# Chained products of a chunked delta rule in three column groups of 32 columns

## The chip, the cores and the metric

The kernel runs on one core of a Trainium2 chip. The metric is the device time of one execution in microseconds, the median of several runs. A profile is one further execution, recorded by the hardware profiler. Engines: PE is TensorE (matmul), PEld its weight load, DVE is VectorE, ACT is ScalarE, POOL is GpSimd, SP is SyncE, which issues DMAs here.

## The reference, cut to what matters

The whole program is a two-layer network (a delta-rule mixer, a mixture of experts, a deformable convolution, a second mixture). The change lies in the first mixer, a delta rule over chunks of 16 tokens. There are B = 8 images, 12 heads of dimension 16 and 256 tokens, so 16 chunks:

```python
def step(S, inp):
    qi, ki, vi, bi = inp
    kk = jnp.einsum('bhid,bhjd->bhij', ki, ki)
    T = eye + jnp.where(strict, bi[..., :, None] * kk, 0.0)
    rhs = bi[..., None] * (vi - jnp.einsum('bhcd,bhde->bhce', ki, S))
    U = jax.scipy.linalg.solve_triangular(T, rhs, lower=True)
    qk = jnp.einsum('bhid,bhjd->bhij', qi, ki)
    O = jnp.einsum('bhcd,bhde->bhce', qi, S) + jnp.einsum('bhij,bhje->bhie', jnp.where(incl, qk, 0.0), U)
    S_new = S + jnp.einsum('bhcd,bhce->bhde', ki, U)
    return (S_new, O)
```

All of it is float32. A float32 matmul shows in the trace as two passes, each a weight load and a matmul.

## The kernel before, in words

The 96 (image, head) pairs are held as G = 16 groups of HPH = 6 heads: 6 heads x 16 are the 96 partitions (HC). Group g is one half of one image's heads. A small 16x16 product of six heads at once is one 96x96 matmul whose standing operand is block-diagonal. DVE makes these block-diagonal operands with `spread` (line 390, its instruction is line 393): a broadcast of the 16 columns over six blocks, times a mask.

Stages follow each other behind barriers of all engines: projection, norm, `delta_blocks`, `delta_solve`, `delta_scan`, `delta_out`.

`delta_blocks` (from line 398) makes, for each chunk n and group g, the products of the beta-scaled keys (`bKd`, standing) with keys, queries and an identity (`kq`, 48 columns moving). The matmul (line 465) moves 96 columns all the same: 48 of its own and 48 of the group behind it, whose results are overwritten by the next matmul; a seventeenth group of zeros ends the tile. Per chunk, ACT fills kq (`stage`, line 444), PE multiplies 16 groups, ACT copies LT (line 450) and nbK (line 451) out of PSUM, and DVE makes nM with `mask` (line 425) after the next chunk's spread. bKd, kq and pK are double buffered by the parity of n. SP meanwhile issues 60 small DMAs that lay out V.

`delta_scan` (from line 531) walks over the 16 chunks. Its chain per chunk is: pR = K S on PE; rn = pR - V on DVE (line 580); pU = T rn on PE; U = copy of pU on ACT (line 632); pD = nbK U on PE; S = S + pD on DVE (line 590). Each product is done in two halves of HG = 8 groups (a = 0, 1). All three are made by `product` (line 650, matmul line 652), which moves 96 columns, 16 of its own and 80 of the five groups behind. Beside the chain, DVE spreads the next chunk's keys (`keys`) and T (`solved`) and makes two half-wide operands (`paired`, line 563, for prQ and prM), ACT makes the third block-diagonal operand bdN (`blocks`, line 615, six instructions) and two masked copies each of S and U (`parted`, line 608). The output product (`out`, line 668) of chunk n - 1 runs on PE after pD of chunk n; it multiplies 96 rows by 32 columns into four groups of 32 PSUM partitions. DVE's order in a step is rn, rn, keys(n + 1), prQ, prM, S, S, solved(n + 1). PE's is pR, pU, pD, out(n - 1). `later_steps` (line 62) writes steps 0, 1, 2 and 15 out and loops over pairs of the others.

Of the kernel before, what the change touches and what calls it, by code (L numbers as in the profile page):

```python
# [25 lines left out]
HC = 96  # L26
NH, HD = 12, 16
HPH = HC // HD
G = B * 2
CH = 16  # L30
# [15 lines left out]
def bcast(ap, axis, n):  # L46

    shape = list(ap.shape)
    return ap.unsqueeze(axis).to_broadcast(shape[:axis] + [n] + shape[axis:])


def steps(eng, n, step):


    step(0, 0)
    with eng.Fori(0, n // 2 - 1) as c:
        step(2 * c + 1, 1)
        step(2 * c + 2, 0)
    step(n - 1, 1)
# [13 lines left out]
def since(eng, sem, value):  # L73

    if not (isinstance(value, int) and value <= 0):
        eng.wait_ge(sem, value)


def exists(i, n):

    return not (isinstance(i, int) and i >= n)
# [236 lines left out]
def values_in_chunks(sp, d, n0, n1):  # L318

    for n in range(n0, n1):  # L320
        t, row = divmod(n * CH, P)
        for h in range(HPH):
            src = d["Vt"][row:row + CH, t, :].rearrange("p (g c) -> p g c", g=G)[:, :, h * HD:(h + 1) * HD]
            sp.dma_start(d["V"][h * CH:(h + 1) * CH, n, :, :], src).then_inc(d["s_v"], 16)
# [65 lines left out]
def spread(eng, k, out, src, g0, g1):  # L390

    n = g1 - g0
    return eng.tensor_tensor(out[:, g0:g1, :].rearrange("p g (h i) -> p g h i", h=HPH),  # L393
                             bcast(src, 2, HPH),
                             bcast(k["bd"][:].rearrange("p (h i) -> p h i", h=HPH), 1, n), ALU.mult)


def delta_blocks(nc, io, k, d):

    H8 = G // 2  # L400
    with ExitStack() as ctx:
        p = Pool(nc, ctx, "db")
        bKd = [p.sb(f"bKd{x}", [HC, G, HC]) for x in range(2)]
        kq = [p.sb(f"kq{x}", [HC, G + 1, 3 * CH]) for x in range(2)]
        flat = [x[:].rearrange("p g i -> p (g i)") for x in kq]
        pK = [p.ps(f"pK{x}", [HC, 2, 512]) for x in range(2)]
        pA = [x[:, :, 0:H8 * 3 * CH].rearrange("p a (g i) -> p a g i", g=H8) for x in pK]
        s_vd, s_kq, s_mm, s_lt, s_nm, s_nk, s_st = p.sems("vd kq mm lt nm nk st")
        block = ctx.enter_context(nc.Block())

        def grouped(buf, n):
            return buf[:, ds(n, 1), :, :].rearrange("p n (a g) i -> p (n a) g i", a=2)

        def keys(n, g0, g1):
            return d["bK"][:, ds(n, 1), g0:g1, :].rearrange("p n g i -> p (n g) i")

        @block.sync
        def _(sp):
            values_in_chunks(sp, d, VFIRST, NCH)

        @block.vector
        def _(v):
            def mask(n, x):
                v.wait_ge(s_nk, n + 1)
                v.tensor_tensor(grouped(d["nM"], n), pA[x][:, :, :, CH:2 * CH],
                                bcast(bcast(k["nincl"][:], 1, H8), 1, 2), ALU.mult).then_inc(s_nm, 1)

            def step(n, x):
                since(v, s_mm, n - 1)
                spread(v, k, bKd[x], keys(n, 0, G), 0, G).then_inc(s_vd, 1)  # L430
                if not (isinstance(n, int) and n == 0):
                    mask(n - 1, 1 - x)

            for x in range(2):
                v.tensor_copy(kq[x][:, 0:G, 2 * CH:3 * CH], bcast(k["stack"][:], 1, G)).then_inc(s_st, 1)
                v.memset(kq[x][:, G:G + 1, :], 0.0).then_inc(s_st, 1)
            steps(v, NCH, step)
            mask(NCH - 1, (NCH - 1) % 2)

        @block.scalar  # L440
        def _(act):
            def stage(n, x):
                since(act, s_mm, n - 1)
                nc.scalar.copy(kq[x][:, 0:G, 0:2 * CH], d["KQ"][:, ds(n, 1), :, :, :].rearrange("p n g a i -> p (n g) (a i)")).then_inc(s_kq, 1)

            def step(n, x):
                if exists(n + 1, NCH):
                    stage(n + 1, 1 - x)
                act.wait_ge(s_mm, n + 1)
                nc.scalar.copy(grouped(d["LT"], n), pA[x][:, :, :, 0:CH]).then_inc(s_lt, 1)  # L450
                nc.scalar.mul(grouped(d["nbK"], n), pA[x][:, :, :, 2 * CH:3 * CH], -1.0).then_inc(s_nk, 1)

            stage(0, 0)
            steps(act, NCH, step)

        @block.tensor
        def _(pe):
            def step(n, x):
                pe.wait_ge(s_vd, n + 1)
                pe.wait_ge(s_kq, n + 1)  # L460
                since(pe, s_nk, n - 1)
                since(pe, s_nm, n - 1)
                for g in range(G):
                    at = (g % H8) * 3 * CH
                    last = pe.matmul(pK[x][:, g // H8, at:at + HC], bKd[x][:, g, :], flat[x][:, g * 3 * CH:g * 3 * CH + HC],  # L465
                                     start=True, stop=True)
                last.then_inc(s_mm, 1)

            pe.wait_ge(s_st, 4)
            steps(pe, NCH, step)  # L470


# [58 lines left out]
def delta_scan(nc, io, k, d):  # L531


    HG = G // 2
    GW = HG + HPH - 1
    PAIRS = HPH // 2
    with ExitStack() as ctx:
        p = Pool(nc, ctx, "dc")
        bdK, bdT, bdN = ([p.sb(f"{y}d{x}", [HC, G, HC]) for x in range(2)] for y in ("K", "T", "nbK"))
        prQ, prM = ([p.sb(f"{y}p{x}", [HC, G, PAIRS * CH]) for x in range(2)] for y in ("Q", "nM"))  # L540
        S = [p.sb(f"S{x}", [HC, 2, GW, HD]) for x in range(2)]
        rn = p.sb("rn", [HC, 2, GW, HD])
        U = p.sb("U", [HC, 2, GW, HD])
        S2 = [p.sb(f"S2{x}", [HC, G, 2, HD]) for x in range(2)]
        U2 = [p.sb(f"U2{x}", [HC, G, 2, HD]) for x in range(2)]
        pR = [p.ps(f"pR{a}", [HC, GW, HD]) for a in range(2)]
        pU = [p.ps(f"pU{a}", [HC, GW, HD]) for a in range(2)]
        pD = [p.ps(f"pD{a}", [HC, GW, HD]) for a in range(2)]
        pO = [p.ps(f"pO{x}", [P, 4, PAIRS * CH]) for x in range(2)]
# [92 lines left out]
            later_steps(act, NCH, step)  # L642
            result(NCH - 1, (NCH - 1) % 2)

        def wide(tile, a, g):
            return tile[:, a, g:g + HPH, :].rearrange("p g i -> p (g i)")

        @block.tensor
        def _(pe):
            def product(out, blocks, tile, a, sem):  # L650
                for g in range(HG):
                    last = pe.matmul(out[:, g:g + HPH, :].rearrange("p g i -> p (g i)"),  # L652
                                     blocks[:, a * HG + g, :], wide(tile, a, g), start=True, stop=True)
                last.then_inc(sem, 1)

            def out(n, x, a):

                if a == 0:
                    pe.wait_ge(s_q, n + 1)
                    pe.wait_ge(s_m, n + 1)  # L660
                    pe.wait_ge(s_s2, 2 * n + 2)
                    pe.wait_ge(s_u2, 2 * n + 2)
                    since(pe, s_oc, n - 1)
                for h in range(2):
                    for part, (parted, moving) in enumerate(((S2, prQ), (U2, prM))):
                        for j in range(4):
                            g = a * HG + 2 * j + h
                            last = pe.matmul(pO[x][32 * j:32 * j + 32, 2 * a + h, :], parted[x][:, g, :, :].rearrange("p q i -> p (q i)"),
                                             moving[x][:, g, :], start=part == 0, stop=part == 1)
                if a == 1:  # L670
                    last.then_inc(s_o, 1)

            def step(n, x):
                pe.wait_ge(s_k, n + 1)
                for a in range(2):
                    pe.wait_ge(s_s, 2 * n + a + 1)
                    product(pR[a], bdK[x], S[x], a, s_r)
                pe.wait_ge(s_t, n + 1)
                for a in range(2):
                    pe.wait_ge(s_rn, 2 * n + a + 1)  # L680
                    product(pU[a], bdT[x], rn, a, s_u)
                pe.wait_ge(s_n, n + 1)
                for a in range(2):
                    pe.wait_ge(s_uc, 2 * n + a + 1)
                    product(pD[a], bdN[x], U, a, s_dl)
                if not (isinstance(n, int) and n == 0):
                    for a in range(2):
                        out(n - 1, 1 - x, a)

            pe.wait_ge(s_tail, 3)  # L690
            later_steps(pe, NCH, step)
            for a in range(2):
                out(NCH - 1, (NCH - 1) % 2, a)
# [1435 lines left out]
```

## Time and profile before

| | us |
|---|---|
| median of 3 runs | 1371.89 (1371.36 to 1372.28) |
| the profiled execution, its own time | 1377.39 |
| its span in the profile | 1375.7 |
| matmuls of delta_blocks, first to last start | 107.7 to 158.8 |
| matmuls of delta_scan, first to last start | 212.2 to 363.3 |

The profiled execution is 5.5 us longer than the median; its span runs from the first to the last instruction. PE's weight load overlaps its matmuls, and the ends of matmuls are modelled, so starts are the better guide. The granted clock is a share of TensorE's 2.4 GHz; its two levels are 2.4 and 1.2 GHz.

### The profile page before, as it was taken

Reading aid. Unit: us, or ns where it says so; the run is one execution under the profiler, and the core shown is the slowest. Engines: PE = TensorE matmul, PEld = TensorE weight load, DVE = VectorE, ACT = ScalarE, POOL = GpSimd, SP = SyncE. Lnnn points to the kernel's source line nnn. Section 1 sums busy time; section 2 is a strip of 40 time slices with the busy share of each in tenths; the row PEclk is TensorE's granted clock in tenths of the full one; section 3 lists DMA queues with packets and bytes.
Section 4 is the critical chain, followed back from the end, with each engine's and each line's share of the span. In section 5 each row is a group of like instructions: output and inputs, shape, how many; then the busy total and the mean of one; then the engine's idle time right before and its main releaser. Section 6 shows DMA issues by size and latency. Waiting matters only on the chain. (4 is left out here: it accounts for less than half of the span.)

```text
span 1375.7 us, 23710 instructions
## 1 busy us (share of the span) xinstructions
PE 1094.3 (80%) x8554; PEld 878.6 (64%) x8555; DVE 635.5 (46%) x1363; ACT 404.8 (29%) x717; POOL 120.6 (9%) x162
## 2 busy tenths in 40 slices
PE   7848718999860299999967999999935189999997
PEld 5638718999750177777743777777734167777775
DVE  5646686666442022222214444444358743454443
ACT  3433315555210011111102222222221044554553
POOL 0000000000015300000014111100003100000000
PEclk9979858999955599999986999999975589999999
DMA  2011000000097101111101000000001000000000
GB/s 60 29 17 22 8 0 2 2 0 0 3 284 207 53 29 34 34 34 34 34 24 38 14 14 12 11 0 0 0 13 72 16 1 1 7 7 6 6 13 12
DMA packets 52120, 39.63 MB, mean 29 GB/s; under 512 B 30977, under 2 KB 47105, under 8 KB 51745
## 3 DMA queue, kind: packets, MB, share of 16 engines
q1 hardware_dynamic: 47074, 28.68, 8.0%
q0 software_dynamic: 4992, 10.23, 2.3%
q8 instruction: 34, 0.56, 0.2%
q14 instruction: 20, 0.16, 0.0%
HBM read 24.73 MB, written 12.58 MB: 27 GB/s over the span
## 5 line engine op out<-in xcount | busy, mean ns | idle before, releaser
L979 PE MATMUL et_pH<-ffn_wf,et_xT 96*128 x320 | 118.8, 516 | 3.8 <-DVE et_xT L1019 0.6
L1692 PE MATMUL mx_pF<-mx_yC,all_w 97*128 97x256 f32 x384 | 100.7, 412 | 1.4 <-ACT mx_yC L1606 0.8
L1175 PE MATMUL dc_pK<-conv_wd,dc_tC 96*128 96x432 f32 x256 | 97.8, 542 | 0.0
L1197 PE MATMUL dc_pY<-dc_yk,dc_sm 128*128 128x192 f32 x576 | 95.7, 327 | 0.7 <-ACT dc_sm L1136 0.7
L1197 PEld LDWEIGHTS dc_pY<-dc_yk,dc_sm 128*128 128x128 f32 x576 | 93.4, 190 | 3.8 <-issue 3.8
L1907 DVE TENSOR_REDUCE mx_nmz<-mx_pS 128x8 f32<-128x2048 f32 x24 | 55.0, 2293 | 83.6 <-PE mx_pS L1737 83.5
L957 ACT ACTIVATE et_hid<-et_pH 128x768 f32<-128x768 f32 x40 | 32.4, 811 | 201.9 <-PE et_pH L979 201.9
L1692 PEld LDWEIGHTS mx_pF<-mx_yC,all_w 97*128 97x128 f32 x384 | 75.3, 204 | 24.5 <-issue 8.7
L979 PEld LDWEIGHTS et_pH<-ffn_wf,et_xT 96*128 96x128 f32 x320 | 59.7, 197 | 46.9 <-issue 16.6
L996 PEld LDWEIGHTS et_pO<-ffn_wp,et_hT 128*128 128x128 f32 x480 | 80.3, 190 | 12.0 <-issue 2.0
L1027 DVE COPY et_ys<-et_pO 128x192 f32<-128x192 f32 x40 | 14.3, 358 | 159.1 <-PE et_pO L996 159.1
L996 PE MATMUL et_pO<-ffn_wp,et_hT 128*128 x480 | 84.7, 326 | 1.1 <-DVE et_hT L1024 1.1
L1175 PEld LDWEIGHTS dc_pK<-conv_wd,dc_tC 96*128 96x128 f32 x256 | 49.4, 196 | 43.1 <-issue 43.1
L970 PE MATMUL et_pX<-all_ident,et_xs 128*96 128x128 f32 x80 | 15.8, 280 | 56.2 <-DMA et_xs<-tokens_by_expert 56.2
L1633 ACT ACTIVATE mx_pe<-mx_pS 128x1024 f32<-128x1024 f32 x48 | 46.5, 1021 | 33.0 <-PE mx_pS L1753 32.9
L652 PE MATMUL dc_pR<-dc_S,dc_Kd 96*96 96x96 f32 x512 | 49.6, 258 | 6.9 <-DVE dc_Kd L393 5.5
L1265 DVE TENSOR_TENSOR conv_y<-dc_pY,conv_pb 128x384 f32<-128x384 f32 (+1 forms) x8 | 4.5, 558 | 109.6 <-PE dc_pY L1197 109.6
L465 PE MATMUL db_pK<-db_kq,db_bKd 96*96 96x96 f32 x512 | 49.2, 258 | 7.2 <-DVE db_bKd L393 7.2
L465 PEld LDWEIGHTS db_pK<-db_kq,db_bKd 96*96 96x96 f32 x512 | 47.2, 173 | 9.5 <-issue 8.5
L652 PEld LDWEIGHTS dc_pR<-dc_S,dc_Kd 96*96 96x96 f32 x512 | 47.1, 172 | 8.5 <-issue 7.7
L1127 ACT COPY dc_yk<-dc_pK 128x432 f32<-128x432 f32 x64 | 33.2, 518 | 65.3 <-PE dc_pK L1175 65.3
L970 PEld LDWEIGHTS et_pX<-all_ident,et_xs 128*96 128x96 f32 x80 | 10.2, 129 | 58.6 <-issue 57.2
(275 smaller groups left out, 2000.2 us busy)
## 6 DMA issues: line engine op xcount, KB each, us to landing
ffn_wf<-in_wf SPq DMA_DIRECT2D x8, 576.0 KB
ffn_wp<-in_wp SPq DMA_DIRECT2D x8, 576.0 KB
tokens_by_expert<-re_zero SPq DMA_DIRECT2D x1, 3840.0 KB, 14.4
et_xs<-tokens_by_expert SPq DMA_DIRECT2D x40, 96.0 KB, 1.8
outputs_by_expert<-et_ys POOLq DMA_DIRECT2D x40, 96.0 KB, 1.9
dp_xs<-in_x SPq DMA_DIRECT2D x8, 192.0 KB
delta_V<-delta_Vt SPq DMA_DIRECT2D x96, 16.0 KB
out<-mx_yo SPq DMA_DIRECT2D x8, 192.0 KB, 2.1
```

Source lines behind the costliest of these rows:

```text
L465: last = pe.matmul(pK[x][:, g // H8, at:at + HC], bKd[x][:, g, :], flat[x][:, g * 3 * CH:g * 3 * CH + HC], start=True, stop=True)
L652: last = pe.matmul(out[:, g:g + HPH, :].rearrange("p g i -> p (g i)"), blocks[:, a * HG + g, :], wide(tile, a, g), start=True, stop=True)
L957: nc.scalar.activation(hid[:].rearrange("p (a c) -> p a c", a=2), pH[:, :, 0:HW], ACT.Gelu_apprx_tanh).then_inc(s_gl, 1)
L970: last = pe.transpose(x3[:, h, :], xs[x][:, h * HC:(h + 1) * HC], k["ident"][:])
L979: last = pe.matmul(pH[:, a, 0:HW], xT[x][:, h, :], f["wf"][:, h, ds(e, 1), a * HW:(a + 1) * HW].rearrange("p e c -> p (e c)"), start=h == ...
L996: last = pe.matmul(pO[x][:, 0:C], hT[:, j // 3, j % 3, :], f["wp"][:, ds(e, 1), j, :].rearrange("p e c -> p (e c)"), start=j == 0, stop=j ...
L1127: nc.scalar.copy(yk[:, t, q * QK:(q + 1) * QK], pK[q % 2][:, 0:QK]).then_inc(s_yk, 1)
L1175: last = pe.matmul(pK[q % 2][:, 0:QK], tC[:, h, t * P:(t + 1) * P], wd[:, h, q * QK:(q + 1) * QK], start=h == 0, stop=h == 1)
L1197: last = pe.matmul(y3[:, t, :], sm[:, q, t * P:(t + 1) * P], yk[:, q % 2, (q // 2) * C:(q // 2 + 1) * C], start=q == 0, stop=q == NK - 1)
L1633: last = nc.scalar.activation(pe_[:, 2 * a:2 * a + 2, :, :], pS[:, 2 * a:2 * a + 2, :, :], ACT.Exp)
L1692: last = pe.matmul(bank[:, a, :], w1[:, h, col + a * P:col + (a + 1) * P], yC[x][:, h, :], start=h == 0, stop=h == 1)
L1907: v.tensor_reduce(nmz[:, :, :, 0].rearrange("p t q -> p q t"), pS[:], AXX, ALU.max, negate=True).then_inc(s_nm, 1)
```

## The change

Every 96x96 matmul of the two stages becomes three matmuls of 96 rows by 32 columns. Matmul h takes columns 32h to 32h + 31 of the block-diagonal operand as its standing part and writes PSUM partitions 32h to 32h + 31, which is column group h. In `delta_scan` the moving part falls from 96 columns to 32 (the group's own 16 and 16 of the next group). In `delta_blocks` it falls from 96 columns to the group's own 48, and the extra group of zeros goes. The spreads, the order of the work, the buffers and the semaphores stay.

```diff
-        kq = [p.sb(f"kq{x}", [HC, G + 1, 3 * CH]) for x in range(2)]
-        flat = [x[:].rearrange("p g i -> p (g i)") for x in kq]
+        kq = [p.sb(f"kq{x}", [HC, G, 3 * CH]) for x in range(2)]
...
-                v.memset(kq[x][:, G:G + 1, :], 0.0).then_inc(s_st, 1)
...
                 for g in range(G):
-                    at = (g % H8) * 3 * CH
-                    last = pe.matmul(pK[x][:, g // H8, at:at + HC], bKd[x][:, g, :], flat[x][:, g * 3 * CH:g * 3 * CH + HC],
-                                     start=True, stop=True)
+                    for h in range(HPH // 2):
+                        at, rows = (g % H8) * 3 * CH, slice(32 * h, 32 * h + 32)
+                        last = pe.matmul(pK[x][rows, g // H8, at:at + 3 * CH], bKd[x][:, g, rows], kq[x][:, g, :],
+                                         start=True, stop=True)
                 last.then_inc(s_mm, 1)
 
-            pe.wait_ge(s_st, 4)
+            pe.wait_ge(s_st, 2)
...
-    GW = HG + HPH - 1
+    GW = HG + 1
     PAIRS = HPH // 2
...
-        def wide(tile, a, g):
-            return tile[:, a, g:g + HPH, :].rearrange("p g i -> p (g i)")
-
...
             def product(out, blocks, tile, a, sem):
+
                 for g in range(HG):
-                    last = pe.matmul(out[:, g:g + HPH, :].rearrange("p g i -> p (g i)"),
-                                     blocks[:, a * HG + g, :], wide(tile, a, g), start=True, stop=True)
+                    for h in range(PAIRS):
+                        rows = slice(32 * h, 32 * h + 32)
+                        last = pe.matmul(out[rows, g:g + 2, :].rearrange("p g i -> p (g i)"), blocks[:, a * HG + g, rows],
+                                         tile[:, a, g:g + 2, :].rearrange("p g i -> p (g i)"), start=True, stop=True)
                 last.then_inc(sem, 1)
```

## Rows read from the trace of the kernel before

**Rows 1.** The page's busy time, share of the span and instructions of each engine.

```profile
PE 1094.3 (80%) x8554; PEld 878.6 (64%) x8555; DVE 635.5 (46%) x1363; ACT 404.8 (29%) x717; POOL 120.6 (9%) x162
```

**Rows 2.** Busy us by stretch: length, engines (instructions), granted clock, DMA share, GB/s.

```profile
107.70:113.20 5.50, 5.45 (x34) 5.48 (x35) 1.62 (x1) 0.01 (x1) 0.00 (x0) 0.50 0.18 22
113.20:159.10 45.90, 43.78 (x480) 41.75 (x479) 30.16 (x29) 16.83 (x44) 0.00 (x0) 1.00 0.17 19
...
212.10:223.60 11.50, 11.40 (x95) 11.43 (x96) 5.92 (x7) 3.27 (x10) 0.00 (x0) 0.69 0.01 1
223.60:353.40 129.80, 128.44 (x2243) 125.83 (x2242) 88.07 (x114) 70.43 (x184) 0.00 (x0) 1.00 0.00 1
353.40:363.90 10.50, 10.07 (x232) 9.77 (x224) 4.13 (x7) 3.38 (x10) 0.00 (x0) 1.00 0.01 3
...
1000.00:1030.00 30.00, 11.26 (x58) 10.66 (x56) 16.50 (x20) 9.68 (x11) 0.00 (x0) 0.74 0.02 7
```

**Rows 3.** Lines 652 and 668: instructions, ns min/median/max, first and last start.

```profile
L652 PE MATMUL dc_pR<-dc_S,dc_Kd x512: 248/248/447, 212.2 to 356.2; 96*96 96x96 f32 x171
...
L668 PE MATMUL dc_pO<-dc_nMp,dc_U x512: 204/206/206, 232.1 to 363.3; 96*32 96x48 f32 x171
```

**Rows 4.** Timeline of scan step 14: start us, us, what, [idle before <- releaser].

```profile
343.56 0.27 PE L668 MATMUL dc_pO<-dc_nMp,dc_U 96*32 96x48 f32 x8
...
343.64 0.27 PE L668 MATMUL dc_pO<-dc_Qp,dc_S 96*32 96x48 f32 x8
...
344.27 2.79 PEld L652 LDWEIGHTS dc_pR<-dc_S,dc_Kd 96*96 96x96 f32 x32
...
346.08 0.29 DVE L580 TENSOR_TENSOR dc_rn<-dc_pR,delta_V 96x128 f32<-96x128 f32 x1 [0.57 <-PE dc_pR L652]
346.98 2.80 PEld L652 LDWEIGHTS dc_pU<-dc_rn,dc_Td 96*96 96x96 f32 x32
...
348.70 0.26 ACT L632 COPY dc_U<-dc_pU 96x128 f32<-96x128 f32 x1 [3.09 <-PE dc_pU L652]
349.29 0.95 DVE L563 TENSOR_TENSOR dc_Qp<-delta_KQ,all_bp 96x768 f32<-96x768 f32 x1
349.70 2.80 PEld L652 LDWEIGHTS dc_pD<-dc_U,dc_nbKd 96*96 96x96 f32 x32
...
350.15 0.95 DVE L563 TENSOR_TENSOR dc_nMp<-delta_nM,all_bp 96x768 f32<-96x768 f32 x1
...
351.09 2.49 ACT L615 ACTIVATE dc_nbKd<-delta_nbK,all_bd 96x256 f32 x6
351.34 0.28 DVE L590 TENSOR_TENSOR dc_S<-dc_S,dc_pD 96x128 f32<-96x128 f32 x1 [0.24 <-PE dc_pD L652]
...
352.70 0.28 DVE L590 TENSOR_TENSOR dc_S<-dc_S,dc_pD 96x128 f32<-96x128 f32 x1 [1.08 <-PE dc_pD L652]
...
352.91 1.75 DVE L393 TENSOR_TENSOR dc_Td<-delta_LT,all_bd 96x1536 f32<-96x1536 f32 x1
```

**Rows 5.** Timeline of one step of the blocks stage.

```profile
119.26 2.79 PEld L465 LDWEIGHTS db_pK<-db_kq,db_bKd 96*96 96x96 f32 x32 [0.18 <-DVE db_bKd L393]
119.37 0.37 ACT L450 COPY delta_LT<-db_pK 96x256 f32 x1 [2.04 <-PE db_pK L465]
...
120.17 0.42 DVE L425 TENSOR_TENSOR delta_nM<-db_pK,all_nincl 96x256 f32 x1 [0.96 <-ACT delta_nbK L451]
120.51 1.75 DVE L393 TENSOR_TENSOR db_bKd<-delta_bK,all_bd 96x1536 f32<-96x1536 f32 x1
...
122.46 2.79 PEld L465 LDWEIGHTS db_pK<-db_kq,db_bKd 96*96 96x96 f32 x32 [0.41 <-issue]
```

**Rows 6.** Timeline: SP's DMA issues in the blocks stage.

```profile
106.71 39.49 SPq L324 DMA_DIRECT2D delta_V<-delta_Vt  x58
```

**Rows 7.** DMA queues from 211 to 262 us, and all DMA from 262 to 357 us.

```profile
q8 instruction: 6, 0.10, 0.7%
...
DMA packets 0, 0.00 MB, mean 0 GB/s; under 512 B 0, under 2 KB 0, under 8 KB 0
```

## The prediction

> **What bounds the kernel now.** I read the page's table of engines first: PE is busy for 1094.3 us, more than any other engine [rows 1]. Busy time is an average over stages, so the second view is the busy time stretch by stretch. In the scan's steady part PE is busy for 128.44 of 129.80 us at a granted clock of 1.00 (2.4 GHz), while DVE is busy for 88.07 and ACT for 70.43 [rows 2]. That stretch is the 14 steps n = 1 to 14, so a step lasts 129.8 / 14 = 9.27 us, and PE alone sets it. In the blocks stage PE is busy for 43.78 of 45.90 us and DVE for 30.16; 15 steps pass there, 3.06 us each [rows 2]. Third, the timeline of one scan step says what PE does in 9.27 us: pR starts at 344.27, pU at 346.98, pD at 349.70, so each product of 16 groups takes 2.72 us, and it is cut into 32 passes (two per fp32 matmul), 85 ns each [rows 4]. Three products are 8.16 us. The output product follows. Its 64 passes go in eight merged rows of eight, 85 ns from row to row (343.56, 343.64): 0.68 us [rows 4]. Changes between the two kinds of matmul and the loop's branch make up the rest.
>
> **What a matmul in column groups costs.** The output product already has the form that the change gives the chained ones: 96 rows by 32 columns standing, in groups of columns that follow each other. A single pass of it lasts 206 ns from read to end, one of the 96-wide form 248 ns [rows 3], yet eight passes go by in 85 ns [rows 4]: four groups work at once, and a wave of four passes, 48 columns wide, takes 42.5 ns. That is 48 columns at two cycles of 2.4 GHz (40 ns) and 2.5 ns over. A wave of three passes 32 columns wide is not in the trace. From below it is 26.7 + 2.5 = 29 ns; from above 42.5 ns, the wave of the wider moving. I take 32 ns, an estimate nearer to the lower end, because the 96-wide pass too keeps to its columns (80 ns of 85); the rest covers the weight load, which for 32 columns must now fit into a shorter wave. A price of nothing is excluded by the columns that still have to pass.
>
> **Scan, step by step.** Each 96x96x96 matmul becomes three of 96x32x32, so a group costs two waves, a half (8 groups) 16 waves = 0.51 us, a product 1.02 us where it was 2.72. PE's work in a step falls from about 9.0 to 3 x 1.02 + 0.68 = 3.75 us at 2.4 GHz. What is late next is DVE. Its step is two spreads (1.75 us each; keys has the shape of the one at 352.91), two paired spreads (0.95), two rn (0.29) and two S (0.28) [rows 4]: 6.54 us by durations. An instruction starts some 0.08 us before its forerunner's recorded end (349.29 to 350.15 is 0.86 for one of 0.95), which over eight gives 5.9; I take 6.0. The change leaves these spreads alone.
>
> Does anything else exceed 6.0? From rn to S, PE does half a pU (0.51, and 0.28 until ACT sees it, as from pU's start at 346.98 to the copy at 348.70 less its 1.36 us of half product), ACT copies (0.26), then pD needs 0.51 for each half: about 2.5 us for the second half, behind which S waits. DVE meanwhile runs keys and both paired spreads, 3.65 us [rows 4]. So S no longer waits for pD; the 1.08 us of idle shown there go. On the other side, pR's first half ends under the spread solved (1.75 us). ACT is busy for 70.43 / 14 = 5.0 us of a step [rows 2], below 6.0; the longest of it, 2.49 us for the nbK blocks [rows 4], is needed one step later.
>
> **The clock.** PE would be busy for about 60% of a step, in bursts with gaps of about 1 us. In a stretch where PE was busy for 11.26 of 30 us the granted clock was 0.74, and at the head of the scan it was 0.69 [rows 2], so part of the steps may run at 1.2 GHz. At that level a wave takes 64 ns, a product 2.05, the output product 1.36, PE's step 7.5 us, PE's again; at the lower end of the wave (53 ns) it is 6.5, between them 7.0. A slow PE is a full PE, so it should return to the fast level. I take the middle of 6.0 and 7.0, 6.5 us per step, with 6.0 and 7.5 as its ends.
>
> Head and tail. Step 0 runs at 0.5 and lasts 11.5 us now [rows 2]; with products of 2.05 us it is limited by DVE and the chain together to 6.3. The last step and both last outputs take 10.5 us now; without keys in the way they take 6.5 at full clock and 9.3 at half, I take 7.9. Scan before: 11.5 + 129.8 + 10.5 = 151.8. After: 6.3 + 14 x 6.5 + 7.9 = 105.2. **Gain 46.6 us** (31 to 55 with the ends of step and tail).
>
> **Blocks.** Here moving stays 48 wide, so a wave costs the measured 42.5 ns and a product of 32 waves 1.36 us, not 2.72. PE's start to the next start is 3.2 us (119.26 to 122.46), but two chains, of even and odd steps, run side by side [rows 5]. One chain: a product, 0.28 us until ACT copies LT, 0.80 until the mask starts (119.37 to 120.17), 0.34 until the spread (120.51), 1.75 for it, and about 0.1 to PE, for the step after next. That is 2.72 + 3.27 = 5.99 for two steps, against 2 x 3.06 = 6.12 measured. With 1.36 it is 4.63, or 2.32 per step, above DVE's 1.75 + 0.42 less overlaps; with the 0.04 that the present step has over this sum I take 2.36. At 1.2 GHz a product is 2.6 us and the step 3.0, no gain. Middle 2.7: 15 x (3.06 - 2.7) = 5.4 us. The first product, at a clock of 0.50, took from 107.7 to 113.2 with the copy's wait [rows 2]; with 32 waves of 80 ns it takes 2.9, so 2.6 less. **Gain 8.0 us** (3.5 to 13). SP cannot stretch it: its loads of V are issued from 106.71 on for 39.49 us [rows 6], to 146.2, just ahead of the earliest end of the stage. The two memsets of kq that go, and the shorter tails of S, rn and U, are a few small DVE instructions ahead of the loops, costed at nothing; if they counted it would be a gain.
>
> **Sum.** 46.6 + 8.0 = 54.6 us off the profiled execution's 1377.4 us (span 1375.7): 1322.8. The median of the runs is 5.5 us below that execution, so 1371.9 - 54.6 = **1317.3 us**. All later stages move forward unchanged.
>
> **A cost that no wave shows: instructions.** A step of PE is 48 matmuls of four records and 128 of the outputs, 320; it becomes 144 x 4 + 128 = 704, and the loop's body of two steps 1408. While the first steps ran, PE's instruction queue moved 6 packets, 0.10 MB; from 262 to 357 us, while the loop ran, no packet moved at all [rows 7]. So a body of 640 records stays on the chip; one of 1408 is not in the rows I use. The Trainium skill, page "Runtime: NRT & Kernel Launch", section "Instruction fetch mechanics", says that a taken branch whose target lies outside a window of two 16 KiB pages forces a DMA fetch before execution continues, and that PE has 128 KiB. By the window alone the present body would be fetched again on each turn; the trace disagrees, with 0 packets, and by the 128 KiB, 2048 instructions on that page, the new body would fit, which is the sum above.
>
> **Rivals.**
> - *The loop's code is fetched again.* For it: the body more than doubles. Against it: the empty stretch in [rows 7]. A packet takes 0.7% of 16 engines over 51 us, divided by 6: 0.95 us. Six turns, of which some 2 us each reach the path (the first packet and its start), cost 12 us: 1329 us. All five or six packets exposed would be 31 us. Chance 0.13.
> - *Half clock and dear waves.* If PE stayed at 1.2 GHz and a wave cost its upper bound (80 ns), a step would be 3 x 2.56 + 1.36 = 9.0 us, still PE's: 1360 us. Against it: the measured 2.5 ns over. Chance 0.06.
> - *Weight loads do not overlap.* Three loads of 32 columns are again 96 columns; were they the limit, a wave would be 85 ns as now and nothing would change: 1372 us. Against it: the output product's four loads fit into 42.5 ns. Chance 0.02.
> - *Slower: three matmuls that read the same moving columns run one after another.* The output product's four have four different movings. Then a group costs 6 x 32 = 192 ns where it costs 170, a scan product 3.07 us, and 48 of them 17 us more; in blocks six passes of 42.5 make a product of 4.1, two steps 7.4, 15 x 0.6 = 9 us more: 1398 us. It decides as soon as a serial pass costs more than 85 / 3 = 28 ns. Nothing in the rows says that a shared source serialises. Chance 0.04.
>
> **How the numbers follow.** The forecast has 0.75: 1317 us. Its own range is 1303 (steps of 6.0 and 2.36) to 1337 (steps of 7.5 and 3.0). That holds the usual fetch case too, so the range is 1303 to 1338; beyond it lie the last three rivals and the dear end of the first, under 0.2. A change under 0.2% can't be told from none here. All but the last two cases are faster by far: faster 0.94, same 0.02, slower 0.04.
>
> **What would show it.** The spread solved and keys should follow each other on DVE with next to no idle before S and rn, at 6.0 to 7.5 us per step; a scan product's 96 passes should take about 1.0 us at clock 1.00; ACT's LT copies should lie 2.3 to 3.0 us apart. Wrong would be: waves of three above 43 ns at full clock, DVE idle before S, or instruction packets in every turn of the scan's loop.

## The result and the profile after

The changed kernel takes **1337.61 us** (median of 4 runs, 1336.08 to 1340.18), the kernel before 1372.09 beside it: a ratio of 0.9765, 95% interval [0.9743, 0.9787]. It is faster, as forecast, but by 34.5 us where 54.6 were worked out, and 1337.61 lies just inside the upper end of the range (1338).

Trace against trace, the span falls from 1375.7 to 1335.4 us, 40.3. Stage by stage, from the first to the last instruction of each:

| stage | before, us | after, us | measured | predicted |
|---|---|---|---|---|
| blocks, first product to last nbK or mask | 107.75 to 160.22 | 108.76 to 157.51 | -3.7 | -8.0 |
| scan, first pR to the first product of delta_out | 212.20 to 364.69 | 209.11 to 330.71 | -30.9 | -46.6 |
| delta_out, first to last product's start | 7.76 | 9.14 | +1.4 | 0 |
| everything behind that | 1003.30 | 995.54 | -7.8 | 0 |

A stage ahead of the blocks that ended 1.0 us later and a solve 0.4 us shorter close the sum. The last line is no work of the change: the profiled execution of before lay 5.5 us above its median, and the same later code took from 992.1 to 1003.5 us in the traces of this study. So 15.7 us are missing in the scan, 4.3 in the blocks, 1.4 in delta_out, whose first 2.9 us ran at a clock of 0.50 (1.00 throughout before).

The page's busy time after, for [rows 1]; PE has half as many instructions again:

```profile
PE 1020.8 (76%) x12650; PEld 804.6 (60%) x12651; DVE 631.2 (47%) x1361; ACT 403.7 (30%) x717; POOL 120.6 (9%) x162
```

Busy time by stretch after, for [rows 2] (length, PE, PEld, DVE, ACT, POOL with instructions, granted clock, DMA share, GB/s): the blocks' first product, its other 15 steps, the scan's step 0, steps 1 to 4, steps 5 to 14, and the tail.

```profile
108.70:111.60 2.90, 2.84 (x108) 2.87 (x111) 1.63 (x1) 0.01 (x1) 0.00 (x0) 0.50 0.19 23
111.60:156.40 44.80, 41.47 (x1439) 38.83 (x1431) 30.16 (x29) 16.84 (x44) 0.00 (x0) 0.50 0.19 21
209.10:218.30 9.20, 6.95 (x357) 6.69 (x360) 7.67 (x10) 5.52 (x15) 0.00 (x0) 0.50 0.02 4
218.30:258.50 40.20, 28.05 (x1400) 26.55 (x1394) 24.86 (x32) 19.16 (x51) 0.00 (x0) 0.50 0.02 5
258.50:317.90 59.40, 47.33 (x3583) 44.18 (x3576) 58.42 (x80) 48.40 (x131) 0.00 (x0) 0.94 0.00 0
317.90:330.70 12.80, 6.75 (x320) 6.20 (x321) 3.17 (x7) 2.90 (x9) 0.00 (x0) 0.58 0.01 3
```

The scan has two halves. In the fifth row DVE is busy for 58.42 of 59.40 us: from rn to rn its steps last 6.48 and then 5.86 to 5.90 us, the bound by DVE that the prediction put at 6.0. In the fourth row nothing is full: PE 28 of 40 us, DVE 25, at a clock of 0.50 (1.2 GHz). Steps 0 to 4 last 7.64, 10.81, 9.90, 10.52 and 9.53 us, the last four longer than the 9.27 us of a step before the change [rows 2].

A full step of the late half, from the timeline after, for [rows 4]:

```profile
298.97 1.10 PEld L651 LDWEIGHTS dc_pR<-dc_S,dc_Kd 96*32 96x32 f32 x96 [0.43 <-DVE dc_S L589]
298.97 1.21 PE L651 MATMUL dc_pR<-dc_S,dc_Kd 96*32 96x32 f32 x96 [0.29 <-DVE dc_S L589]
299.04 1.74 DVE L393 TENSOR_TENSOR dc_Td<-delta_LT,all_bd 96x1536 f32<-96x1536 f32 x1
...
300.70 0.47 DVE L579 TENSOR_TENSOR dc_rn<-dc_pR,delta_V 96x128 f32<-96x128 f32 x2
...
301.10 1.74 DVE L393 TENSOR_TENSOR dc_Kd<-delta_KQ,all_bd 96x1536 f32<-96x1536 f32 x1
301.12 1.21 PE L651 MATMUL dc_pU<-dc_rn,dc_Td 96*32 96x32 f32 x96 [0.95 <-DVE dc_rn L579]
...
302.77 0.94 DVE L562 TENSOR_TENSOR dc_Qp<-delta_KQ,all_bp 96x768 f32<-96x768 f32 x1
```

DVE's instructions follow each other without an idle note, and PE now waits for DVE. A product's 96 passes take 1.21 us with the last one's 196 ns of way to PSUM, so 32 waves of (1.21 - 0.20) / 32 = 31.6 ns. The starts in the records come in threes 7 ns apart, 31.5 ns from three to three. The estimate was 32.

The head, PE alone, from the timeline after. The note in brackets is idle time ahead of the row; "issue" means that the profile shows nothing that PE waited for.

```profile
217.35 1.65 PE L651 MATMUL dc_pR<-dc_S,dc_Kd 96*32 96x32 f32 x81 [1.72 <-issue]
...
220.81 1.11 PE L651 MATMUL dc_pU<-dc_rn,dc_Td 96*32 96x32 f32 x49 [0.95 <-issue]
...
224.56 0.55 PE L651 MATMUL dc_pD<-dc_U,dc_nbKd 96*32 96x32 f32 x19 [1.25 <-issue]
...
228.68 1.12 PE L651 MATMUL dc_pR<-dc_S,dc_Kd 96*32 96x32 f32 x50 [1.45 <-issue]
...
232.41 0.59 PE L651 MATMUL dc_pU<-dc_rn,dc_Td 96*32 96x32 f32 x20 [1.23 <-issue]
```

PE stops in the middle of a product, 82, 50, 19 passes ahead of its end, every 3.5 to 4.1 us, for 0.95 to 1.72 us. No semaphore or engine stands behind it. From one stop to the next PE always does 126 to 128 passes (82 of pR and 46 of pU between the first two), each a weight load and a matmul: some 256 records. The DMA view says what moved; PE's instruction queue from 209 to 257 us, and then from 257 to 318 us, for [rows 7]:

```profile
q8 instruction: 13, 0.21, 1.9%
...
q8 instruction: 1, 0.02, 0.1%
```

Thirteen packets of 16 KB arrive while steps 0 to 4 run, 3.4 to 4.6 us apart, and the next one at 317.7, where the code of the last step begins. So the stalls have the period of the packets, one stop comes per some 256 records, and the stops end when code runs for the second time. A packet of 0.21 MB / 13 = 16 KB thus holds some 256 records.

One step of the blocks after, for [rows 5], and the LT copies around it:

```profile
126.71 0.37 ACT L448 COPY delta_LT<-db_pK 96x256 f32 x1 [1.83 <-PE db_pK L464]
...
126.85 2.78 PE L464 MATMUL db_pK<-db_kq,db_bKd 96*32 96x48 f32 x96 [0.29 <-DVE db_bKd L393]
...
129.77 0.37 ACT L448 COPY delta_LT<-db_pK 96x256 f32 x1 [1.90 <-PE db_pK L464]
```

The product still takes 2.78 us, because the waves are 80 ns wide at 1.2 GHz instead of 85 ns passes at 2.4. The whole stage stayed at 0.50, and the copies lie 3.0 us apart.

### The profile page after: what moved, and what is told of

Read it like the earlier page. It is cut to its first block and busy times, and to the rows that moved or that the text cites. A ratio compares the mean times of both kernels' runs of the same rounds, so it can differ in the third digit from the quotient of the medians.

```text
span 1335.4 us, 31900 instructions
## 1 busy us (share of the span) xinstructions
PE 1020.8 (76%) x12650; PEld 804.6 (60%) x12651; DVE 631.2 (47%) x1361; ACT 403.7 (30%) x717; POOL 120.6 (9%) x162
## 5 line engine op out<-in xcount | busy, mean ns | idle before, releaser
L1691 PE MATMUL mx_pF<-mx_yC,all_w 97*128 97x256 f32 x384 | 98.0, 404 | 1.4 <-ACT mx_yC L1605 0.8
L1174 PE MATMUL dc_pK<-conv_wd,dc_tC 96*128 96x432 f32 x256 | 94.8, 529 | 0.0
L464 PE MATMUL db_pK<-db_kq,db_bKd 96*32 96x48 f32 x1536 | 44.3, 281 | 8.3 <-DVE db_bKd L393 7.8
L464 PEld LDWEIGHTS db_pK<-db_kq,db_bKd 96*32 96x32 f32 x1536 | 41.7, 168 | 11.2 <-issue 9.1
L1018 DVE COPY et_xT<-et_pX 96x256 f32<-96x256 f32 x40 | 16.4, 410 | 54.9 <-PE et_pX L969 54.9
L945 POOL DMA_DIRECT2D outputs_by_expert<-et_ys x40 | 21.7, 542 | 222.7 <-DVE et_ys L1026 222.7
```

The lines of the kernel that those rows point to most:

```text
L464: last = pe.matmul(pK[x][rows, g // H8, at:at + 3 * CH], bKd[x][:, g, rows], kq[x][:, g, :], start=True, stop=True)
L1174: last = pe.matmul(pK[q % 2][:, 0:QK], tC[:, h, t * P:(t + 1) * P], wd[:, h, q * QK:(q + 1) * QK], start=h == 0, stop=h == 1)
L1691: last = pe.matmul(bank[:, a, :], w1[:, h, col + a * P:col + (a + 1) * P], yC[x][:, h, :], start=h == 0, stop=h == 1)
```

## Theories

**Loading (A).** Code that runs for the first time comes in packets of 256 records, one every 3.4 to 4.6 us in this trace. A step of 320 records needs one per 7.4 us (9.27 x 256 / 320) and hides it. A step of 704 needs 2.75, which at 3.8 us each is 10.4 us, whatever PE could do. On PE, `later_steps` writes steps 0, 1 and 2 out, loops over pairs from 3 to 14, and writes step 15 out; so steps 0 to 4 and 15 run as new code.

**Clock (B).** The head is slow because TensorE is at 1.2 GHz there, for which the blocks stage or the chain itself is to blame, and the stalls only accompany it.

For the blocks a question of its own: does the form in column groups keep TensorE at 1.2 GHz, or does the stage fall on either level?

## The experiments

**The scan's change alone.** The blocks function is that of before.

```
-def delta_blocks(...):  three groups of 32 columns, kq without its zero group
+def delta_blocks(...):  as before the change, 96x96 standing and moving
```

> The changed scan with the blocks stage of before. From the two traces the blocks stage gave 3.7 us of the gain (107.72 to 159.12 before, 108.73 to 156.41 after) and the scan 30.9. If the two parts are independent this kernel takes 1337.6 + 3.7 = 1341 us. If instead the low clock that the changed blocks stage leaves behind is what slows the head of the scan, the head gets faster here: steps 1 to 4 fall from 10.2 us towards 6 to 7 and the time to about 1326 us.

Measured: 1340.56 us (1338.54 to 1347.25), ratio 0.9774 [0.9751, 0.9797]. Windows of the blocks stage and of scan steps 1 to 4:

```profile
108.00:159.50 51.50, 49.62 (x512) 47.41 (x512) 31.69 (x30) 16.84 (x44) 0.00 (x0) 0.94 0.17 19
218.00:259.00 41.00, 27.52 (x1363) 26.00 (x1363) 25.00 (x33) 20.80 (x56) 0.00 (x0) 0.50 0.02 5
```

The blocks run at 0.94 and the head of the scan is slow all the same: 6.55, 11.08, 9.63, 10.79 and 9.79 us, of which PE idles 0.7 to 3.9 us per step with "issue" beside it. The scan lasts 120.8 us (121.6 in the changed kernel). So the blocks' clock does not make the head slow.

**The blocks' change alone.**

```
-def delta_scan(...):  three groups of 32 columns, moving 32 wide
+def delta_scan(...):  as before the change, 96x96 standing and moving
```

> The changed blocks stage with the scan of before. Independent parts: 1372.1 - 3.7 = 1368.4 us, granted clock 0.5 through the whole blocks stage as in the changed kernel. If the prediction's blocks sum (8.0 us) held and only the changed kernel's run was unlucky, 1364 us and a mixed clock.

Measured: 1359.86 us (1359.47 to 1361.43), ratio 0.9925 [0.9902, 0.9949]. The blocks stage behind its first product:

```profile
110.65:150.30 39.65, 29.85 (x1439) 27.73 (x1432) 29.90 (x29) 16.86 (x44) 0.00 (x0) 0.80 0.21 24
```

The same stage with the same code as in the changed kernel, yet at a mean clock of 0.80 instead of 0.50: 43.6 us from end to end where the changed kernel takes 48.8 and the one before 52.5. The gain in the blocks is thus 8.9 us here and 3.7 there. The median lies below both expected times (1368.4 and 1364); in the trace, the unchanged stages behind delta_out took 994.8 us, 8.5 less than in the trace of before.

**The loop from step 1.** PE's program has step 0 written out, steps 1 to 14 in the loop and step 15 behind it through the helper that starts its loop one step earlier; a semaphore is raised by 2 ahead so that one wait keeps its form.

```
-    since(pe, s_oc, n - 1)
+    pe.wait_ge(s_oc, n + 1)
...
-later_steps(pe, NCH, step)
+pe.wait_ge(s_oc, 2)
+steps(pe, NCH, step)
```

> The changed kernel with TensorE's program of the scan written as step 0, a loop over steps 1 to 14 and step 15 (the changed kernel writes out 0, 1, 2 and 15 and loops from 3). The same instructions are executed in the same order. Theory A, the first pass through new code is limited by loading instructions: only steps 0, 1, 2 and 15 are first passes now, steps 3 and 4 take 5.9 instead of 10.5 and 9.5 us, the time falls by some 8 us to 1329. Theory B, the head is slow because TensorE runs at 1.2 GHz until 262 us: steps 1 to 4 stay at about 10 us and the time at 1337.6.

Measured: 1330.08 us (1319.32 to 1332.3), ratio 0.9685 [0.9634, 0.9736]. Windows of the steps 0 to 2, of 3 to 14 and of the tail:

```profile
207.70:236.50 28.80, 19.82 (x992) 18.85 (x992) 20.03 (x25) 14.18 (x37) 0.00 (x0) 0.50 0.02 5
236.50:305.00 68.50, 53.64 (x4091) 50.20 (x4089) 66.61 (x91) 54.90 (x148) 0.00 (x0) 0.95 0.00 0
305.00:318.30 13.30, 8.23 (x573) 7.56 (x564) 6.76 (x12) 6.45 (x18) 0.00 (x0) 0.86 0.01 4
```

Steps 0 to 2 last 7.84, 10.67 and 10.29 us, step 3 6.47, all later ones 5.87, and from the last rn to delta_out it is 9.3 us instead of 12.4. The fast half begins exactly where the loop body comes round for the first time, two steps earlier than in the changed kernel, and the clock rises with it. The arithmetic of no step was touched. The scan takes 110.5 us, 11.1 less. Theory A gave 1329 us, B 1337.6: A holds. Of the 11.1 us, the steps gave 7.8, as A says, and the tail 3.1; its code is the same in both kernels, and with the changed scan it took from 9.3 to 12.4 us from trace to trace.

**All steps written out.** The opposite: no loop on PE in the scan, so that every step runs as new code.

```
-later_steps(pe, NCH, step)
+for n in range(NCH):
+    step(n, n % 2)
```

> The changed kernel with TensorE's scan program written out for all 16 steps, no loop. The same instructions are executed. Theory A (loading): every step is a first pass, steps 5 to 14 take about 10 us instead of 5.9, the time rises by some 40 us to 1378, no longer faster than the kernel before, with one 16 KB instruction packet about every 3.7 us. Theory B (clock): steps 5 to 14 stay at 5.9 us, the time within 3 us of 1337.6.

Measured: 1381.39 us (1378.12 to 1385.74), ratio 1.0075 [1.0048, 1.0102]: 0.75% slower than before the change. Windows of the two halves of the scan:

```profile
211.00:300.00 89.00, 61.91 (x3099) 58.58 (x3099) 56.66 (x73) 44.25 (x116) 0.00 (x0) 0.52 0.02 5
300.00:377.00 77.00, 51.39 (x2533) 48.85 (x2533) 41.08 (x55) 33.19 (x87) 0.00 (x0) 0.50 0.02 4
```

The scan takes 166.3 us, 16 steps of 10.4: the number that 2.75 packets of 3.8 us give. PE's instruction queue moves 26 packets between 220 and 320 us, one per 3.8 us. The clock stays at 0.50 to 0.52 all along. The Trainium skill, page "Runtime: NRT & Kernel Launch", section "Instruction fetch mechanics", says that kernels prefer full unrolling where possible and that the cost of crossing a 16 KiB boundary is mostly hidden. The trace of before agrees with the second part, with 320 records a step; this run disagrees with both, by the 44 us between unrolled and changed kernel.

**Narrow movings without column groups.** One matmul per group again, 96 columns standing, moving 32 wide (48 in the blocks): PE has 320 records a step, as before.

```
-for h in range(PAIRS):
-    rows = slice(32 * h, 32 * h + 32)
-    last = pe.matmul(out[rows, g:g + 2, :]..., blocks[:, a * HG + g, rows], tile[:, a, g:g + 2, :]...)
+last = pe.matmul(out[:, g:g + 2, :]..., blocks[:, a * HG + g, :], tile[:, a, g:g + 2, :]...)
```

> The changed kernel without its column groups: one matmul per group again, 96 columns standing, but the moving 32 columns wide in the scan and 48 in the blocks stage, as in the changed kernel. PE's records per scan step fall from 704 to 320, as before the change. Theory A (what a pass costs is the moving's columns; what the changed kernel lost in the scan's head is the loading of its many instructions): a product of 32 passes of 32 to 45 ns, 1.0 to 1.4 us at the fast clock, no idle put down to issue in the head's steps, which take 6.5 to 7.5 us instead of 9.5 to 10.8, loop steps 5.9: about 15 us under the changed kernel, 1322 us (1316 to 1330). Theory B (a 96-column weight load, not the moving, is what 85 ns per pass paid for): passes stay near 85 ns, the scan step stays PE's at 9.0 to 9.3 us and the kernel takes 1365 to 1372 us, so the column groups are what the change lives by.

Measured: 1524.97 us (1524.33 to 1526.19), ratio 1.1115 [1.1082, 1.1148]; both expectations lie 150 us and more below it. Groups of instructions in the scan (count, busy us, mean ns of one, idle), matmuls and weight loads, and the scan as one window:

```profile
L648 PE MATMUL dc_pU<-dc_rn,dc_Td 96*96 96x32 f32 x512 | 84.9, 347 | 0.0
```

```profile
L648 PEld LDWEIGHTS dc_pU<-dc_rn,dc_Td 96*96 96x96 f32 x512 | 83.8, 280 | 0.0
```

```profile
243.29:515.40 272.11, 270.94 (x2560) 268.00 (x2561) 98.05 (x127) 77.41 (x203) 0.00 (x0) 0.50 0.00 1
```

A product's 32 passes take 5.31 us (84.9 / 16): 31 starts 160 ns apart and a last pass of 347. A moving of 32 columns gains nothing: 160 ns are just what a moving of 96 columns would cost at that clock (twice 80 ns of the 85 in [rows 4]). So the moving does not set the pass. What is left at 96 columns is the standing operand; that its load must fit between two passes is the reading that fits, as Theory B of the expectation has it, though no run separates the load from another cost of a pass with 96 standing columns. Theory B's time was wrong because TensorE never left 1.2 GHz in this scan: 270.94 of 272.11 us busy, clock 0.50, where the wide form of before ran at 1.00 with 128.44 of 129.80 [rows 2]. The Trainium skill, page "TensorE: Matmul & The Clock Gate", section "LDWEIGHTS (loading the stationary operand)", lets the load's time go with the standing columns alone. The trace agrees in kind; an estimate by that section's formula, columns over 1.2, is 80 ns for 96 columns, and the passes lie 160 ns apart here, at 1.2 GHz. In the column groups three loads of 32 and their matmuls go by in one wave of 31.5 ns at 2.4 GHz. The column groups are what the change lives by; narrow movings alone are a loss. Idle time put down to issue was 0.00 us in every step of this scan, with one packet per 12 to 20 us while its code was new.

**The same with the loop from step 1.** The edits of both kernels above.

```
+last = pe.matmul(out[:, g:g + 2, :]..., blocks[:, a * HG + g, :], tile[:, a, g:g + 2, :]...)
...
+steps(pe, NCH, step)
```

> The same without column groups, and the scan's loop on PE begins at step 1 and ends at step 15. Under theory A the head's instructions are no longer what stalls, so this changes next to nothing against the kernel without column groups alone (within 3 us, 1320 us). Under theory B it stays at 1363 to 1372 us.

Measured: 1525.18 us (1523.33 to 1530.43), 0.2 us from the run above. Both expectations lie as far below as in that run. With 320 records a step, where the loop begins changes nothing, so the edit has no worth of its own apart from the loading. As a step lasts 17 us here, packets would be hidden in any case; how much the loading costs in the changed kernel, this pair does not show.

**A fourth group in the blocks.** Each group of matmuls gets a fourth one, whose result nobody reads.

```
-for h in range(HPH // 2):
+for h in (3, 0, 1, 2):    # 3 repeats standing columns 0 to 31 into PSUM partitions 96 to 127
```

> The changed kernel with a fourth matmul per group of the blocks stage, which repeats the first third of the standing columns, writes PSUM partitions 96 to 127 and is read by nobody; the scan is as in the changed kernel. Theory A (the low clock of the blocks stage goes with how much of the TensorE array works at a time: three of four column groups don't bring it up, four do): granted clock near 1.0 from the second or third step on, LT copies about 2.4 us apart instead of 3.0, about 9 us less than the changed kernel: 1328 us. Theory B (the level is where the stage starts and has nothing to do with the number of groups; or the busy share decides): clock 0.50 throughout, LT copies 3.0 to 3.2 us apart, 1337 to 1340 us.

Measured: 1339.68 us (1335.33 to 1345.92), ratio 0.9768 [0.9712, 0.9824]. The blocks stage behind its first product:

```profile
112.71:159.52 46.81, 42.00 (x1920) 39.15 (x1920) 30.16 (x29) 16.85 (x45) 0.00 (x0) 0.51 0.18 20
```

This run's theory A fell: with four groups the stage is at 0.51 as with three.

**A wide first step in the blocks.** Step 0 has the 16 matmuls of before, all others column groups.

```
+if isinstance(n, int) and n == 0:
+    last = pe.matmul(pK[x][:, g // H8, at:at + HC], bKd[x][:, g, :], flat[x][:, g * 3 * CH:g * 3 * CH + HC], ...)
+    continue
```

> The changed kernel, but step 0 of the blocks stage has its products in the form of before (96 by 96 standing, 16 matmuls); all other steps in column groups. Theory A (the narrow products can't hold the fast clock): clock 1.0 for a short stretch after the first wide product and then 0.50 again, LT copies 3.0 us apart, 1337 to 1340 us. Theory B (only the start matters: once at 2.4 GHz the stage stays there): clock 1.0 from about 115 us on, LT copies 2.4 us apart, about 8 us less than the changed kernel: 1330 us.

Measured: 1335.42 us (1332.04 to 1337.87), ratio 0.9726 [0.9681, 0.977]. The stage's first product, the stretch behind it, and the rest:

```profile
110.80:115.40 4.60, 4.57 (x29) 4.60 (x30) 1.59 (x1) 0.00 (x0) 0.00 (x0) 0.50 0.20 24
115.40:125.70 10.30, 6.69 (x390) 6.12 (x388) 8.17 (x8) 4.73 (x13) 0.00 (x0) 1.00 0.21 24
125.70:157.60 31.90, 29.65 (x1056) 27.86 (x1056) 21.63 (x21) 12.15 (x33) 0.00 (x0) 0.52 0.18 20
```

The level rises behind the wide product, and falls back after 10.3 us, in which PE was busy for 6.69. Then it stays down for 30 us with PE busy for 29.65 of 31.90. So a start at 2.4 GHz is not kept, as this run's theory A said; that column groups can't hold the fast clock at all, its reason, is refuted by the last trace below.

**Both edits at once.** The loop from step 1 with each of the two blocks forms.

```
+steps(pe, NCH, step)    # scan: loop from step 1
+for h in (3, 0, 1, 2):    # blocks, first kernel: four groups
+if isinstance(n, int) and n == 0:    # blocks, second kernel: wide first step
```

> The scan whose loop already begins at step 1 and ends at step 15 (1330.1 us) together with the fourth matmul per group in the blocks stage. If both gains add and the fourth group brings the clock up: 1330 less 9 = 1321 us. If the fourth group does nothing: 1330 to 1332 us.

> The scan whose loop already begins at step 1 and ends at step 15 (1330.1 us) together with the wide products in step 0 of the blocks stage. If the start decides the level: 1330 less 8 = 1322 us. If the narrow products fall back to the low clock: 1330 us.

Measured: 1329.98 us (1326.04 to 1333.44), ratio 0.9691 [0.9644, 0.9739], and 1327.64 us (1321.93 to 1330.44), ratio 0.9675 [0.9623, 0.9727]. Blocks behind the first product: in the first kernel two stretches, in the second as a whole.

```profile
112.83:135.00 22.17, 18.84 (x850) 17.49 (x854) 13.66 (x14) 8.09 (x21) 0.00 (x0) 0.50 0.22 25
135.00:148.60 13.60, 8.87 (x702) 8.15 (x692) 11.83 (x11) 6.16 (x17) 0.00 (x0) 1.00 0.23 25
```

```profile
113.30:153.54 40.24, 31.61 (x1440) 29.57 (x1440) 30.07 (x29) 16.86 (x45) 0.00 (x0) 0.75 0.20 22
```

The four-group code that stayed at 0.51 in one trace rises to 1.00 in the middle of the other. Neither form has a level of its own. The scan takes 110.6 and 110.9 us, as with the loop edit alone. The first time is what "does nothing" gave for the fourth group; the second lies between its two expectations.

**The changed kernel once more, and the second of these.** No edit to either kernel; both on one chip.

> The changed kernel itself once more, to see whether the level of the blocks stage is the code's or chance. Theory A (with the same code the stage falls on either level; the column-group waves neither hold nor forbid the fast clock): over six or more executions some 7 to 10 us apart, a median of 1330 to 1338 us, and a traced blocks stage whose mean clock may lie anywhere from 0.5 to 0.8. Theory B (the changed kernel's blocks stage is always at 1.2 GHz, and the fast one of the kernel with only the blocks changed belongs to that kernel): clock 0.50 in the trace and all executions within 4 us around 1337.6.

> The scan with its loop from step 1 to 15 and a wide first step in the blocks stage, once more and with more executions, beside the changed kernel on the same chip. Loading theory: 7.5 us or more under the changed kernel, 1322 to 1330 us, with the first three scan steps alone slow (7, 10 and 10 us) and all later ones 5.9 us. If the earlier gain was the chip's scatter: within 3 us of the changed kernel.

Measured: the changed kernel 1333.09 us (6 runs, five from 1325.53 to 1337.63 and one of 1345.75), ratio 0.9745 [0.9705, 0.9784]; the other 1329.88 us (1324.86 to 1331.73, 6 runs), ratio 0.97 [0.9672, 0.9728]. The blocks behind the first product, scan steps 0 to 4 with a little of step 0's start, steps 5 to 14 and the tail of the changed kernel:

```profile
111.28:148.51 37.23, 25.36 (x1439) 23.32 (x1431) 29.20 (x29) 16.83 (x44) 0.00 (x0) 0.95 0.22 25
201.20:250.30 49.10, 35.68 (x1771) 33.89 (x1774) 32.56 (x41) 25.18 (x67) 0.00 (x0) 0.50 0.02 5
250.30:309.50 59.20, 45.53 (x3556) 42.04 (x3547) 58.72 (x80) 48.15 (x130) 0.00 (x0) 0.99 0.00 0
309.50:321.30 11.80, 4.99 (x324) 4.44 (x324) 2.86 (x7) 2.57 (x8) 0.00 (x0) 0.80 0.01 3
```

The very same code has its blocks at 0.95 here and at 0.50 in the first trace, a clock above what even theory A allowed: 41.2 us instead of 48.8. Two of its steps, from the timeline:

```profile
118.53 0.37 ACT L448 COPY delta_LT<-db_pK 96x256 f32 x1 [0.69 <-PE db_pK L464]
...
119.80 1.56 PE L464 MATMUL db_pK<-db_kq,db_bKd 96*32 96x48 f32 x96 [1.41 <-DVE db_bKd L393]
...
121.50 0.37 ACT L448 COPY delta_LT<-db_pK 96x256 f32 x1 [1.81 <-PE db_pK L464]
...
121.62 1.56 PE L464 MATMUL db_pK<-db_kq,db_bKd 96*32 96x48 f32 x96 [0.26 <-DVE db_bKd L393]
...
123.33 0.37 ACT L448 COPY delta_LT<-db_pK 96x256 f32 x1 [0.68 <-PE db_pK L464]
```

A product of 1.56 us, of which 0.20 is the last pass on its way, is 32 waves of 42.5 ns; two steps take 4.80 us (118.53 to 123.33), 2.40 each. The scan did not follow its blocks: 120.0 us, its steps 0 to 4 again 7.11, 10.81, 9.63, 10.25 and 9.79. What is constant from trace to trace is the loading, what changes is the clock of the blocks.

The tail of this trace separates stalls and clock. Step 15 is new code, and it begins while TensorE is still at 2.4 GHz: PE's first two stops in it, and the stretch until the clock falls.

```profile
311.42 0.89 PE L651 MATMUL dc_pU<-dc_rn,dc_Td 96*32 96x32 f32 x65 [0.90 <-issue]
...
314.93 0.54 PE L651 MATMUL dc_pD<-dc_U,dc_nbKd 96*32 96x32 f32 x32 [1.77 <-issue]
```

```profile
309.00:316.70 7.70, 4.09 (x299) 3.59 (x289) 3.36 (x7) 2.76 (x9) 0.00 (x0) 1.00 0.01 2
```

PE stops at a granted clock of 1.00 as well, 3.51 us and 128 passes from stop to stop. In the new code at 1.2 GHz, stops that follow each other lie 3.4 to 4.4 us apart in all traces. The tail of the loop edit has an interval of 3.40 us at a mean clock of 0.95. So the stalls are not an effect of the low clock, and as far as these two intervals show, a faster TensorE would not shorten the head.

The other kernel's scan took 110.1 us, with 6.83, 10.30 and 9.50 us for its first three steps. Of those 10 us between the two scans the medians show 3.2, and 2.1 without the one execution of 1345.75. That is less than the 7.5 expected and about the 3 us that the expectation named as scatter, and the two intervals overlap: this pair does not show a gain of the loop edit in the whole kernel. The medians of the loop edit and of the first measurement of the change differ by 7.5. The blocks and the later stages scatter by as much between executions (992.1 us behind delta_out in the one trace, 1000.5 in the other, with the same code there; 996.8 to 1000.5 in the four traces with the loop edit). Whether a part of the scan's gain is given back behind it stays open. The lowest medians are those of the loop from step 1, with or without another blocks form: 1328 to 1330 us.

## Where the prediction held and where it missed

The time lies inside the range, but not on the road that the range was drawn for. Its upper end stood for 14 steps of 7.5 us at half clock; what came were four of 9.5 to 10.8 us, held up by a cost that the sum does not have, and ten of 5.9, a mean of 7.15. That the two come out alike is luck.

**Right: the waves.** Three passes of 32 columns take 31.5 ns at 2.4 GHz (32 estimated, 29 to 42.5 as bounds), and three of 48 columns 42.5 ns in the blocks, as carried over from the output product. The rival that weight loads don't overlap, and that of serialised movings, are out.

**Right: DVE is late next.** Once the code had been round, a step lasts 5.87 us, 6.0 by the sum of DVE's durations. The fear that such steps run half at 1.2 GHz was too large for the loop: its clock was 0.94, and 6.5 us a step was taken where 5.93 came. That alone would have gained 5.7 us more over steps 5 to 14 (59.3 where 65 was taken).

**Right: the loop's body stays on the chip.** 1408 records ran with no instruction packet. The first rival, that it is fetched again on each turn, is out.

**Wrong: "a cost that no wave shows: instructions".** The step that failed is the term for instructions: the question was put to the loop's branch alone, and new code was put at nothing, though [rows 7] held it: 6 packets for the first steps, hidden behind a step that PE needed for itself. The divisor changed on both sides: 2.2 times the records in two thirds of the time. A packet per 7.4 us became one wanted per 5.87 / 2.75 = 2.1 us, and they come every 3.4 to 4.6. Steps 0 to 4 were to take 6.3 + 4 x 6.5 = 32.3 us and took 48.4, 16.1 more. The tail, new code too, took 12.4 us from its rn (9.3 to 12.3 in the other traces of this scan), and 1.5 lie ahead of the first rn, together 6.0 more than the 7.9 that stood there. The loop's steps gave 5.7 back. That is 16.4; the scan before was 0.7 longer from pR to delta_out than its three terms, which leaves the 15.7 us. In the traces, the scan's steps gave 7.8 us back with the loop edit, full unrolling added 44.6 to the scan, and a kernel with 320 records a step shows no stop.

**Wrong: "a slow PE is a full PE, so it should return to the fast level".** It was said of the scan; for the blocks the prediction took the middle of the two levels without a further reason. In the first trace the blocks stayed at 0.50 for 45 us with PE busy for 41.47 of 44.80, and with narrow movings alone for 272 us at 270.94 busy. In other executions of the same code the stage was at 0.80 and 0.95. The two ends in the prediction (2.36 and 3.0 us a step) were measured at 2.40 and 3.0; the middle of 2.7 is a mean of two cases. The first product took the 2.9 us forecast. So the 4.3 us missing in the blocks are the 15 steps at the slow end, and in other executions it is a gain of 11.3 us, beyond the 8.0 taken.

**What stays open.** What tips the blocks stage to one level or the other. A fourth group doesn't, nor does a wide first step keep it up. The stalls themselves come at 1.00 as at 0.50, so the new code is their cause. Whether they also bring the clock down in the head is only argued: in the one tail above, the level fell behind the second stop. What the loop edit is worth in the whole kernel is open too, as said above.

## What to carry to other kernels

Count the records that a step issues, and divide: cutting one matmul into three multiplies the instructions, and code that runs the first time arrived at 256 records per 3.4 to 4.6 us here, so a step that has become short and dense is bound by its own code until a loop comes round. Begin loops as early as the program allows, and put peeled steps into them; here that was worth 7.8 us in the scan's steps, and 2 to 8 us between medians. Two levels of the clock are two cases, not a mean: give each its time and its chance.

## What was not expected of the hardware

- New code of PE is no free stream: a step of 704 records took 10.4 us on average (166.3 / 16) when each was new, 5.87 when it was on the chip. PE stopped once per some 256 new records, at 1.00 of the clock as at 0.50.
- A pass with 96 standing fp32 columns took 160 ns at 1.2 GHz with only 32 moving ones, the pitch of a 96-column moving at that clock; three passes with 32 standing columns each share one wave of 31.5 ns at 2.4 GHz.
- TensorE stayed at 1.2 GHz for 272 us with PE recorded as busy for 99.6% of it. So a PE that its records show as busy need not be at 2.4 GHz.
